# First layer's linear weights loaded by another engine, its products in another order, and a new order in the last turn

**Profiler page.** How to read it: one execution, slowest core, us unless ns; L and a number is a source line. 1 busy time by engine, 2 the same in 40 slices (tenths; PEclk the granted TensorE clock), 3 DMA queues, 4 the chain that set the end, 5 groups by cost and what they waited for, 6 DMA issues and landing times.

```text
span 123.1 us, 1889 instructions; the slowest of 8 cores (122.3 to 123.1 us)
## 1 busy us (share of the span) xinstructions
PE 114.0 (93%) x680; PEld 103.9 (84%) x680; DVE 94.0 (76%) x226; ACT 61.9 (50%) x129; POOL 8.3 (7%) x23
## 2 busy tenths in 40 slices
PE   4969999999999999999999999999999999999900
PEld 4959888878988877999988778999999999998700
DVE  0748589989967569774899998655969989687792
ACT  4154547586937315747436557527556222732610
POOL 5020000000000030000000110000011100110030
PEclk9999999999999999999999999999999999999997
DMA  3899967679500000000000000000000030300303
GB/s 109 161 266 324 308 138 198 130 145 293 192 3 0 5 0 0 0 0 0 0 5 0 0 0 0 0 0 5 0 0 3 0 128 12 121 0 0 128 0 128
DMA packets 8184, 8.63 MB, mean 70 GB/s; under 512 B 1264, under 2 KB 8176, under 8 KB 8176
## 3 DMA queue, kind: packets, MB, share of 16 engines
q1 hardware_dynamic: 8176, 8.52, 24.8%
HBM read 6.95 MB, written 1.57 MB: 69 GB/s over the span
## 4 chain that ended last, share of the span: by engine, by line
PE 82%; DVE 6%; DMA 4%; ACT 3%; issue 2%; SPq 1%; POOL 0%
PE bank L358 39%; PE bank L402 17%; PE bank L447 13%; PE bank L506 6%; DMA w_raw<-_L_gnn_W_lin_turned_dram 4%; PE bank L410 3%; PE bank L325 2%; PE bank L308 2%; DVE z L972 2%; DVE z L962 1%; ACT hT L586 1%; DVE nT L841 1%; SPq L250 1%; ACT hT_full L643 0%; DVE u_sum L884 0%
## 5 line engine op out<-in xcount | busy, mean ns | idle before, releaser
L358 PE MATMUL bank<-hT,w 128*128 128x512 f32 (+1 forms) x270 | 53.7, 351 | 0.0
L358 PEld LDWEIGHTS bank<-hT,w 128*128 128x128 f32 x270 | 43.3, 188 | 6.3
L402 PE MATMUL bank<-w,hT 128*128 128x384 f32 x126 | 24.8, 343 | 0.1
L623 ACT ACTIVATE nT<-bank 128x512 fp32r<-128x512 f32 (+1 forms) x30 | 15.2, 511 | 16.6 <-PE bank L358 16.6
L402 PEld LDWEIGHTS bank<-w,hT 128*128 128x128 f32 x126 | 21.7, 188 | 0.6 <-ACT hT L586 0.6
L841 DVE TENSOR_TENSOR nT<-bank,nT 128x512 fp32r<-128x512 f32 (+1 forms) x30 | 17.2, 579 | 5.2 <-ACT nT L623 4.9
L447 PE MATMUL bank<-nT,hT 128*128 128x256 f32 x144 | 19.0, 285 | 0.2 <-DVE nT L841 0.2
L447 PEld LDWEIGHTS bank<-nT,hT 128*128 128x128 f32 x144 | 18.1, 191 | 0.7 <-DVE nT L841 0.6
L629 ACT ACTIVATE h_lin<-lin_full 128x384 fp32r<-128x384 f32 x15 | 7.8, 525 | 8.5 <-DVE lin_full L847 8.3
L506 PE MATMUL bank<-h_lin,expT 128*128 128x386 f32 (+1 forms) x48 | 10.2, 342 | 0.2 <-ACT h_lin L634 0.2
L847 DVE TENSOR_TENSOR lin_full<-bank,bias_row 128x384 f32<-128x384 f32 x15 | 8.2, 550 | 2.0 <-PE bank L402 2.0
(11 more groups left out here) (73 smaller groups left out, 117.5 us busy)
## 6 DMA issues: line engine op xcount, KB each, us to landing
x_in<-in_x_dram SPq DMA_DIRECT2D x8, 192.0 KB, 8.1
w_raw<-in_L_gnn_W_left_dram SPq DMA_DIRECT2D x2, 576.0 KB, 9.0
w_raw<-in_L_gnn_W_right_dram SPq DMA_DIRECT2D x2, 576.0 KB, 10.6
out_dram<-z SPq DMA_DIRECT2D x3, 384.0 KB, 2.5
w_raw<-_L_gnn_W_lin_turned_dram SPq DMA_DIRECT2D x3, 192.0 KB, 5.5
w_raw<-_L_gnn_W_lin_turned_dram SPq DMA_DIRECT2D x1, 576.0 KB, 12.3
adjT<-in_adj_turned_dram SPq DMA_DIRECT2D x2, 256.0 KB, 7.1
adj_in<-in_adj_dram SPq DMA_DIRECT2D x2, 256.0 KB, 8.0
```

Of the source, the lines that this page charges most:

```text
L358: mm = pe.matmul(project_bank(k, first, end), w[ws][:, layer, m, o, c * 128:(c + 1) * 128], hT[g][hs][:, o, first * S:end * S], start=(i = ...
L402: mm = pe.matmul(linear_bank(t, b)[:, 0:H], hT[g][hs][:, c, b * S:(b + 1) * S], w[ws][:, layer, LIN, c, :], start=(i == 0 and not own_bias ...
L623: act.activation(nT[HI][:, c, first:end, m, :], project_bank(k, first, end).rearrange("p (b i) -> p b i", i=S), ACT.Copy).then_inc(project ...
```

**Timings so far.**

| what | value |
|---|---|
| time, median of 3 runs | 124.79 us (124.61 to 137.12) |
| the profiled execution: its time | 124.87 us |
| the profiled execution: span of the slowest core | 123.1 us (cores 122.3 to 123.1) |
| TensorE busy | 114.0 us (93%) |
| VectorE busy | 94.0 us (76%) |
| ScalarE busy | 61.9 us (50%) |
| GpSimd busy | 8.3 us (7%) |
| TensorE's share of the chain that ended last | 82% |
| VectorE's and DMA's shares of that chain | 6% and 4% |

**Task.**

```python
h = jnp.maximum(_layernorm(x, axis=-1), 0.0)
for l in range(2):
    m_left = jnp.einsum('bsh,oh->bso', h, W_left[l])
    m_right = jnp.einsum('bsh,oh->bso', h, W_right[l])
    u_left = jnp.einsum('bih,bjh->bij', h, m_left) / temper
    u_right = jnp.einsum('bih,bjh->bij', h, m_right) / temper
    u = u_left * adj_tri + u_left * diag_mask + u_right * jnp.swapaxes(adj_tri, 1, 2)
    delta_exp_u = jnp.exp(u) * adj
    attention = delta_exp_u / (jnp.sum(delta_exp_u, axis=2, keepdims=True) + 1e-10)
    h_lin = jnp.einsum('bsh,oh->bso', h, W_lin[l]) + b_lin[l]
    ctx = jnp.matmul(attention, h_lin)
    h = jax.nn.relu(_layer_norm(ctx, ln_a[l], ln_b[l]))
return x + h
```

**Patch.** ScalarE, and no longer SyncE, issues the three loads of `W_lin` of the first layer, after the activation that makes it load its square-root table; SyncE issues the four batches of `x` one behind the other. GpSimd makes the low halves of all three chunks (before, VectorE made those of chunks 0 and 2). The products of `first_linears` stand in another order, and the transposes of batches 1 and 3 at other places. In the last turn the bias product of batch 3 goes ahead of the scores; the residual of batches 0 and 1 is cut in two single batches at other places; the residual of batch 2 is made by a ReLU on ScalarE and an addition on GpSimd; and the scaled contexts of batches 2 and 3 stay in PSUM. The diff, without its first lines, which make the two new semaphores:

```diff
@@ -236,7 +238,7 @@
         ROWS = 16 * 3
 
 
-        OUT_PARTS = ((out_done, 1, 0, 0, 2), (out_done, 2, 0, 2, 4), (out_done, 3, 1, 0, 2), (out_done, 4, 1, 2, 3),
+        OUT_PARTS = ((out_done, 1, 0, 0, 2), (out_done, 2, 0, 2, 4), (out_done, 4, 1, 0, 2), (out_done_pool, 1, 1, 2, 3),
                      (out_done, 5, 1, 3, 4))
 
         @block.sync
@@ -254,16 +256,8 @@
                 sp.dma_start(adj_in[:, g], adj_g[g]).then_inc(adj_loaded[g], 16)
 
 
-            def load_lin0(c):
-                sp.dma_start(w_raw[:, 0, c], W_lin_turned[0][c * 128:(c + 1) * 128, :]).then_inc(lin0_loaded[c], 16)
-
-            load_x0(0)
-            load_x0(1)
-            load_lin0(0)
-            load_lin0(1)
-            load_x0(2)
-            load_lin0(2)
-            load_x0(3)
+            for b in range(GROUP):
+                load_x0(b)
             load_raw(1)
             load_raw(2)
             for b in range(GROUP):
@@ -360,6 +354,16 @@
                         i += 1
                 mm.then_inc(project_mm, 1)
 
+            def last_bias():
+
+                pe.wait_ge(project_lo, blocks_done(LAST, 3, 2))
+                pe.wait_ge(const_base, 6)
+                pe.wait_ge(bias_hi, 1)
+                pe.wait_ge(bias_lo, 1)
+                for half in (HI, LO):
+                    pe.matmul(linear_bank(LAST, GROUP - 1)[:, 0:H], mean_of_rows[:, :], bias_half[half][:, :],
+                              start=(half == HI), stop=False)
+
             def linear(t, b, turn_within=None):
                 layer, g = layer_of(t), group_of(t)
                 n = WEIGHTS.index((layer, LIN))
@@ -370,8 +374,6 @@
                         pe.wait_ge(project_lo, blocks_done(t, 4))
                     elif b == 2:
                         pe.wait_ge(linear_full, GROUP * t + 1)
-                    elif b == 3:
-                        pe.wait_ge(project_lo, blocks_done(t, 3, 2))
                 elif t > 0:
                     if b < 2:
                         pe.wait_ge(ctx_normed_act, 2 * (t - 1) + b + 1)
@@ -380,22 +382,12 @@
                     else:
                         pe.wait_ge(linear_full, GROUP * t + b - 1)
                 own_bias = (t, b) == (LAST, GROUP - 1)
-                if own_bias:
-
-                    pe.wait_ge(const_base, 6)
-                    pe.wait_ge(bias_hi, 1)
-                    pe.wait_ge(bias_lo, 1)
-                    for half in (HI, LO):
-                        pe.matmul(linear_bank(t, b)[:, 0:H], mean_of_rows[:, :], bias_half[half][:, :],
-                                  start=(half == HI), stop=False)
                 i = 0
                 for hs, ws in PASSES:
-                    if i == 2 * CH and turn_within is not None:
+                    if i == CH and turn_within is not None:
                         x_turn(*turn_within)
                     if t == 0 and ws == HI:
                         wait_hT(t, hs, b)
-                    elif t == 0:
-                        pe.wait_ge(lin0_lo[2], 1)
                     if b == 0 and n != 0 and (hs, ws) != (LO, HI):
                         pe.wait_ge((weight_hi, weight_lo)[ws][n], parts(n))
                     for c in range(CH):
@@ -417,28 +409,28 @@
                 product(0, HI, LO, 0)
                 pe.wait_ge(weight_hi[0], 2)
                 product(0, HI, HI, 1)
+                x_turn(0, 1)
                 wait_hT(0, LO, 0)
                 product(0, LO, HI, 0)
                 product(0, LO, HI, 1)
-                wait_hT(0, HI, 1)
-                product(1, HI, HI, 0, start=True)
-                product(1, HI, LO, 0)
-                product(1, HI, HI, 1)
+                pe.wait_ge(weight_hi[0], 3)
+                product(0, HI, HI, 2)
+                product(0, LO, HI, 2)
                 pe.wait_ge(lin0_lo[1], 1)
                 product(0, HI, LO, 1)
+                wait_hT(0, HI, 1)
+                for c in range(CH):
+                    product(1, HI, HI, c, start=(c == 0))
+                product(1, HI, LO, 0)
                 product(1, HI, LO, 1)
+                pe.wait_ge(lin0_lo[2], 1)
+                product(0, HI, LO, 2, stop=True).then_inc(linear_mm, 1)
+                product(1, HI, LO, 2)
+                x_turn(0, 2)
                 wait_hT(0, LO, 1)
-                product(1, LO, HI, 0)
-                product(1, LO, HI, 1)
-                pe.wait_ge(weight_hi[0], 3)
-                for b in range(2):
-                    product(b, HI, HI, 2)
-                x_turn(0, 2)
-                for b in range(2):
-                    product(b, LO, HI, 2)
-                pe.wait_ge(lin0_lo[2], 1)
-                for b in range(2):
-                    product(b, HI, LO, 2, stop=True).then_inc(linear_mm, 1)
+                for c in range(CH):
+                    mm = product(1, LO, HI, c, stop=(c == CH - 1))
+                mm.then_inc(linear_mm, 1)
 
             def score_part(t, u, b, c):
 
@@ -509,9 +501,7 @@
 
             warm(WARM)
             x_turn(0, 0)
-            warm(2)
-            x_turn(0, 1)
-            warm(1)
+            warm(3)
             first_linears()
             linear(0, 2, turn_within=(0, 3))
             linear(0, 3)
@@ -558,6 +548,7 @@
                 if k == 1:
                     context(LAST, 0)
                     context(LAST, 1)
+            last_bias()
             scores(LAST, 1)
             scores(LAST, 2)
             linear(LAST, 3)
@@ -577,6 +568,9 @@
                     return
                 act.activation(w[HI][:, layer, m], w_raw[:, n % RAWS], ACT.Copy).then_inc(weight_hi[n], 1)
 
+            def load_lin0(c):
+                act.dma_start(w_raw[:, 0, c], W_lin_turned[0][c * 128:(c + 1) * 128, :]).then_inc(lin0_loaded[c], 16)
+
             def first_linear_weight(c):
                 act.wait_ge(lin0_loaded[c], 16)
                 act.activation(w[HI][:, 0, LIN, c], w_raw[:, 0, c], ACT.Copy).then_inc(weight_hi[0], 1)
@@ -659,17 +653,25 @@
                 act.activation(z[group_of(t)][:, b, :], context_bank(t, b)[:, 0:H], ACT.Identity,
                                bias=c_shift[:, b:b + 1], scale=c_inv[:, b:b + 1]).then_inc(ctx_normed_act, 1)
 
+            def rectify(t, b):
+
+                g = group_of(t)
+                act.wait_ge(out_shifted_dve, GROUP * g + b + 1)
+                act.activation(z[g][:, b, :], z[g][:, b, :], ACT.Relu).then_inc(out_rectified, 1)
+
             touch_root()
+            for c in range(CH):
+                load_lin0(c)
             x_square_root(0, 0, 1)
             x_square_root(0, 1, 2)
             first_linear_weight(0)
             x_turn(0, 0)
             first_linear_weight(1)
+            first_linear_weight(2)
             x_turn(0, 1)
             x_square_root(0, 2, 3)
-            first_linear_weight(2)
+            x_square_root(0, 3, 4)
             x_turn(0, 2)
-            x_square_root(0, 3, 4)
             x_turn(0, 3)
             weight(1)
             weight(2)
@@ -750,6 +752,7 @@
             linear_with_bias(LAST, 3)
             context_square(LAST, 2)
             context_square(LAST, 3)
+            rectify(LAST, 2)
 
         @block.vector
         def _(dve):
@@ -951,15 +954,20 @@
 
                 return 2 * t + (GROUP - 2 if t == LAST else 0) + b
 
+            def scaled(t, b):
+                if t == LAST and b >= 2:
+                    return context_bank(t, b)[:, 0:H]
+                return z[group_of(t)][:, b, :]
+
             def scale(t, b):
                 dve.wait_ge(ctx_square, GROUP * group_of(t) + b + 1)
-                dve.tensor_tensor(z[group_of(t)][:, b, :], context_bank(t, b)[:, 0:H], a_row[:, :],
+                dve.tensor_tensor(scaled(t, b), context_bank(t, b)[:, 0:H], a_row[:, :],
                                   ALU.mult).then_inc(ctx_normed_dve, 1)
 
             def shift(t, b, done):
                 dve.wait_ge(ctx_inv, done)
                 dve.wait_ge(ctx_normed_dve, scaled_before(t, b) + 1)
-                dve.scalar_tensor_tensor(out=z[group_of(t)][:, b, :], in0=z[group_of(t)][:, b, :],
+                dve.scalar_tensor_tensor(out=z[group_of(t)][:, b, :], in0=scaled(t, b),
                                          scalar=c_inv[:, b:b + 1], in1=b_row[:, :], op0=ALU.mult,
                                          op1=ALU.add).then_inc(out_shifted_dve, 1)
 
@@ -972,22 +980,18 @@
                 dve.scalar_tensor_tensor(out=z[g][:, own, :], in0=z[g][:, own, :], scalar=0.0, in1=x_in[g][:, own, :],
                                          op0=ALU.max, op1=ALU.add).then_inc(out_done, 1)
 
-            x_statistics(0, 0)
-            x_moment(0, 0)
-            x_statistics(0, 1)
-            x_moment(0, 1)
-            x_reciprocal(0, 0, 1, 1)
-            x_normalise(0)
-            x_reciprocal(0, 1, 2, 2)
-            x_normalise(1)
-            first_linear_weight(0)
+            for b in range(2):
+                x_statistics(0, b)
+                x_moment(0, b)
+            for b in range(2):
```

(19 more changed lines are left out.)

**Predicted.** TensorE was taken to set the pace of the whole middle, so only the two ends count: start plus 0.25 us, end minus 0.75, about 0.5 us less, predicting 124.3 us, range 123.2 to 125.4.

**Outcome.** The edit cost 1.4% of the run time.

The kernel takes 126.62 us after the change against 124.79 us before (medians of 5 runs each): 1.0135 times the time, with a 95% interval of 1.0101 to 1.0169. It is slower, by about 1.7 us. The profiled execution took 126.79 us, with a span of 125.1 us on its slowest core, core 3; the same core was the slowest before, with 123.1 us.

A forecast was written before the change was run, and what follows sets the result against it.

The forecast's parts named there:

- The step that failed: At the start: ScalarE can issue the first W_lin load only after its table activation, ending at 2.30 us, some 0.6 us later.
- a W_lin that lands 0.4 us late: At the start: W_lin's first chunk, sharing the engines with x and the next weights, was taken to land 0.4 us later.
- an x that arrives early: At the start: all of x arrives earlier, so the 0.50 us wait for the fourth batch's transposed half goes.
- the whole start: Stretch up to TensorE's first products: later W_lin and low-half wait, less a saved x wait, cost about 0.25 us.
- The strongest way to the other side: Slower case: W_lin, competing with x and following weights, lands 2 us or more later, giving about 126.3 us; slower by over 2%: 0.03.
- a wait for GpSimd's low half of the first chunk: At the start: GpSimd takes 1.01 us, VectorE about half, and the second product waits for it: plus 0.35 us.
- The gain of 0.50 us: At the start: with x earlier, the wait for the fourth batch's transposed half, 0.50 us, goes.
- The end: Last turn: bias product moved into a TensorE gap, minus 0.3 us; batch 2's residual off VectorE's final chain, minus 0.4; together minus 0.75.

**Why the prediction was wrong.**

The forecast was 124.3 us, 0.5 us less than before; it came out at 126.62 us, 1.8 us more by the medians.

**The step that failed** is the sentence that ScalarE can issue the W_lin loads only after its table activation, some 0.6 us later than SyncE did. The trace shows the issue at 0.94 us, during the table load, where it was 1.70 us before. From the wrong moment followed the wrong victim: I priced a W_lin that lands 0.4 us late and an x that arrives early, 0.25 us for the whole start. In fact the early W_lin took DMA time from the second batch of x, issued at 1.23 us. VectorE could begin the statistics of that batch at 4.90 to 6.61 us, depending on the core, instead of 4.11 to 4.59 us. And a wait was missing from the sum: VectorE has these statistics ahead of the normalisation of the first batch, so TensorE's first transposes waited too.

**The main cause of the loss** is this move of the W_lin loads. With the loads put back on SyncE alone, and all the rest of the change kept, the kernel took 0.9983 times the time before instead of 1.0135; with the loads moved alone, in the kernel before, it took 1.0206 times. The effect reaches the end through TensorE's idleness and clock: on the slowest core TensorE sat idle for 2.24 us before the first transposes, then ran at a granted clock of 0.50 (1.2 GHz) from 10 to 12 us, and needed 9.18 us from the first product with W_lin to the first projection, where five cores of the same execution needed 7.86 to 8.16. TensorE opens with products that only warm it, 9 of them in both kernels. Four more, with x as late as ever, brought the changed kernel to 0.9987 times the time before; the same four in the kernel before gave 1.0014.

So most of the loss is TensorE's slow products behind the idle stretch. The longer warming gave back 1.5%, from 1.0135 to 0.9987. What is then left of the loss, about 0.5% against the kernel before with only the new last turn (0.9934), is as large with the loads put back (0.9983), so the late x itself adds nothing to it that these runs resolve, each being known to about 0.3%. In one execution of ten, though, x came so late on one core that the warming did not reach it. The cores of the changed kernel's profiled execution say the same: core 4 idled for 1.53 us with its products still fast, and ended at 122.8 us; core 2 idled for only 0.84 us, but its first three transposes took 0.90 us where core 4's took 0.55, and it ended at 123.8 us.

**The strongest way to the other side** was named as W_lin landing 2 us late, for 126.3 us. The time was close by luck; it was x that was late. W_lin is late when the loads wait for the square root: issued at 2.33 us, the kernel took 1.0427 times the time before. Had the wait that I assumed existed, the loss would have been three times what it was, and not 0.25 us.

**The start's other terms.** The sum had 0.35 us for a wait for GpSimd's low half of the first chunk. With the loads back, on core 3, TensorE waits 0.20 us there and its weight load 0.46, so the size was about right. The gain of 0.50 us from an x that no longer makes TensorE wait for a transposed half did not come: a 0.51 us step of this kind, for the third batch, is still in the chain at 14.26 us. VectorE reaches the third batch no sooner (its statistics begin at 9.59 us, 8.63 before), and with the loads put back a weight load of TensorE still waits 0.39 us for this half. The new last turn alone gave 0.9934, and with the new order of products, but the old loads, 0.9983, so the new order costs about 0.6 us with the old loads. ScalarE's wait of 0.89 us for the last chunk, ahead of the second batch's transposed half, is where the trace shows part of it; it was not tried by itself.

**The end** was right in its sum: 0.75 us were forecast, and the last turn alone measured 0.9934 times the time before, about 0.8 us. In the trace the bias product fills the gap in front of the scores, and the residual of batch 2 has left VectorE's chain; what each of the two is worth was not measured apart.

**What to carry to other kernels.**

When a load is moved to another engine's queue, read from the trace when it is really issued, and what is in flight at that moment: a load that starts earlier can be paid for by the one that is needed first. Look at the program order of the engine that waits, too: here one late batch held up the batch that was already there. Look at how long TensorE idles behind its warming products on the slowest core, since a late operand there costs the delay and, what was more here, the slow products that follow. And price parts of a change alone: here a gain of 0.8 us at the end lay hidden under a loss of 2.5 us at the start (1.0135 against 0.9934).

**What the runs showed of the hardware.**

- **Loads on two queues share the time.** With W_lin issued at 0.94 us on ScalarE's queue the second batch of x landed after 5.36 us on the slowest core; with W_lin issued at 2.33 us x was on time and the first chunk of W_lin landed some 6 us after its issue. The Trainium skill, "DMA: Bandwidth & Descriptors", section "Issuing engines are not separate DMA queues", says that loads of all issuing engines run on the same 16 DMA engines and interleave; both runs agree.
- **The same load varies between the cores.** In one execution of the changed kernel the second batch of x was ready by 4.90 us on one core and at 6.61 us on another; the slowest core sets the time.
- **The granted clock does not show every slow stretch.** In the changed kernel's profile cores 1 and 4 both read a granted clock of 1.00 from 6 to 16 us, yet core 1 took 0.90 us for the same transposes that took core 4 0.55, and 1.49 us for the same warming products that took it 0.83. TensorE's timeline of core 1, and then of core 4:

```profile
7.34 0.90 PE L302 MATMUL bank<-ident,z 128*128 128x128 f32 x3 [1.51 <-DVE z L823]
8.03 1.49 PE L294 MATMUL bank<-ident 128*128 128x128 f32 x6
```

```profile
6.86 0.55 PE L302 MATMUL bank<-ident,z 128*128 128x128 f32 x3 [1.53 <-DVE z L823]
7.25 0.83 PE L294 MATMUL bank<-ident 128*128 128x128 f32 x6
```

Both had idled for 1.5 us. The trace's first record of the clock, at full speed, is at 11.21 us on core 1 and at 10.25 us on core 2, whose transposes also took 0.90 us, and at 4.48 to 6.81 us on the other six cores; time ahead of the first record reads as 1.00. By the durations cores 1 and 2 were slow up to there. The durations of equal products are the safer sign.
